# An adaLN block with linear attention and a quantized FFN: four modulation rows computed from split operands

## The diff under test

- Each late row's 512 x 512 block of wmod is split into a high part, which ScalarE copies (`row_high`), and a low part, by VectorE for the first row and by GpSimd for the other three (`row_low`). The parts stand in the buffers of the output projection and of the FFN weight, two by two.
- silu(c) is split too. High parts stand in columns 0 to 3 and low parts in columns 32 to 35 of one 36-column operand in the room of `crow`. A row is then eight matmuls of 36 x 512 in the split type, and VectorE adds the two groups of PSUM rows in two passes (`row_in`).
- `late_row(0)` keeps its place; `late_row(1)` goes from behind vv(0, 2) to behind kk(1, 0). Transposes, FFN weight parts and chunk sums change places in the queues, as the diff shows. The FFN weight's first block goes ahead of chunk 2's sums, and the sign step of ga goes ahead too.
- The third input load goes ahead of the fourth late block of wmod, and the loads wait for low parts instead of rows.

```diff
@@ -137,6 +137,10 @@
         MOD_ROWS = (GA, GB, SB, CB1)
+
+        STC = 36
+        st_hl = crow[:, 0:KB * STC].rearrange("p (k c) -> p k c", c=STC)
+        ROW_HL = ((wp_hi, wp_lo), (wd_hi, wd_lo), (wp_hi, wp_lo), (wd_hi, wd_lo))
         MOD_ROOM = ((2, wof), (5, misc), (3, wof), (4, xr))
@@ -153,8 +157,8 @@
             sem, ("casa_ok", "casa_cp", "col_ok", "ca1_ok", "sa_ok", "saw_ok", "saw_cp", "bias_ok", "bias_cp"))
-        row_ok, row_cp, row_up, rows_fin, wd_q, wd_t, wd_cp, wds_ok, wd_hi_ok, wd_lo_ok = map(
-            sem, ("row_ok", "row_cp", "row_up", "rows_fin", "wd_q", "wd_t", "wd_cp", "wds_ok", "wd_hi_ok", "wd_lo_ok"))
+        rhi_ok, rlo_ok, st_ok, row_lo, row_ok, row_cp, row_up, rows_fin, wd_q, wd_t, wd_cp, wds_ok, wd_hi_ok, wd_lo_ok = map(
+            sem, ("rhi_ok", "rlo_ok", "st_ok", "row_lo", "row_ok", "row_cp", "row_up", "rows_fin", "wd_q", "wd_t", "wd_cp", "wds_ok", "wd_hi_ok", "wd_lo_ok"))
@@ -315,15 +319,15 @@
             spill(0)
-            sp.wait_ge(row_ok, 1)
+            sp.wait_ge(rlo_ok, 1)
             load_wmod(2)
+            load_xa(2)
             sp.wait_ge(w_lo_ok, Q_ + 1)
             load_wmod(3)
-            load_xa(2)
             spill(1)
...
             sp.dma_start(rows_dram[:, GB, :], rows[0:NB, GB, :]).then_inc(gb_st, 16)
-            sp.wait_ge(row_ok, 3)
+            sp.wait_ge(rlo_ok, 3)
             sp.dma_start(wof[:, :, :], wo_v).then_inc(wo_ld, 16)
@@ -575,10 +579,15 @@
             def late_row(m):
-                grp, room = MOD_ROOM[m]
-                pe.wait_ge(wmod_ld[grp], 16)
+
+                hi, lo = ROW_HL[m]
+                pe.wait_ge(st_ok, 3)
+                pe.wait_ge(rlo_ok, m + 1)
                 pe.wait_ge(*((hlo_ok, 3), (saw_cp, 2), (saw_cp, 3), (row_cp, 2))[m])
-                mod_row(ROW_BANKS[m], room).then_inc(row_ok, 1)
+                for kb in range(KB):
+                    pe.matmul(ROW_BANKS[m][0:STC, :], st_hl[:, kb, :], hi[:, kb, :], start=kb == 0, stop=False)
+                    last = pe.matmul(ROW_BANKS[m][0:STC, :], st_hl[:, kb, :], lo[:, kb, :], start=False, stop=kb == KB - 1)
+                last.then_inc(row_ok, 1)
@@ -613,21 +622,21 @@
             vv(0, 1)
+            kk(0, 2)
+            vv(0, 2)
             ta(1, 0)
             ta(1, 1)
-            kk(0, 2)
-            vv(0, 2)
-            late_row(1)
+            kk(0, 3)
             ta(1, 2)
             ta(1, 3)
-            kk(0, 3)
             vv(0, 3)
             kk(1, 0)
+            late_row(1)
             vv(1, 0)
...
             kk(1, 1)
+            vv(1, 1)
             shift_columns(Q_)
-            vv(1, 1)
             late_row(2)
@@ -640,13 +649,13 @@
             vv(2, 0)
+            kk(2, 1)
             for kb in range(KB):
                 ffn_weight_columns(kb)
-            kk(2, 1)
             vv(2, 1)
+            kk(2, 2)
             ta(3, 0)
             ta(3, 1)
-            kk(2, 2)
             vv(2, 2)
@@ -871,11 +880,13 @@
                     act.wait_ge(wo_ld, 16)
+                    act.wait_ge(row_ok, 4)
                     when(act, o_done, TT * CB * m)
...
                 act.wait_ge(c_ok, NB)
+                act.wait_ge(row_ok, 4)
                 nc.scalar.activation(crow[:, :], ek[:, :], ACT.Identity).then_inc(chi_ok, 1)
@@ -938,6 +949,13 @@
+            def row_high(m):
+                grp, room = MOD_ROOM[m]
+                act.wait_ge(wmod_ld[grp], 16)
+                if m >= 2:
+                    act.wait_ge(row_ok, m - 1)
+                nc.scalar.activation(ROW_HL[m][0][:, :, :], room[:, :, :], ACT.Identity).then_inc(rhi_ok, 1)
+
             def wd_copy(kb):
@@ -959,16 +978,20 @@
             h_high(0, 3)
+            row_high(0)
             act.wait_ge(bias_cp, 3)
...
             exp_k(0, 1)
+            exp_k(0, 2)
             h_high(1, 0)
             h_high(1, 1)
-            exp_k(0, 2)
+            row_high(1)
             h_high(1, 2)
             h_high(1, 3)
+            row_high(2)
             exp_k(0, 3)
+            row_high(3)
             exp_k(1, 0)
@@ -978,11 +1001,11 @@
             exp_k(2, 0)
+            exp_k(2, 1)
             wd_copy(0)
...
             wd_copy(3)
-            exp_k(2, 1)
             wd_high(3, 0)
@@ -1244,6 +1267,13 @@
         def _(pool):
+            def row_low(m):
+                hi, lo = ROW_HL[m]
+                pool.wait_ge(rhi_ok, m + 1)
+                for kb in range(KB):
+                    last = nc.gpsimd.tensor_tensor(lo[:, kb, :], MOD_ROOM[m][1][:, kb, :], hi[:, kb, :].bitcast(f32), ALU.subtract)
+                last.then_inc(rlo_ok, 1)
+
             def rstd_a(j):
@@ -1299,7 +1329,10 @@
             rstd_a(1)
+            row_low(1)
+            row_low(2)
             rstd_a(2)
+            row_low(3)
             rstd_a(3)
@@ -1685,11 +1718,20 @@
+            def row_low():
+                dve.wait_ge(rhi_ok, 1)
+                nc.vector.tensor_tensor(wp_lo[:, :, :], MOD_ROOM[0][1][:, :, :], wp_hi[:, :, :].bitcast(f32),
+                                        ALU.subtract).then_inc(rlo_ok, 1)
+
             def row_in(m):
                 r = MOD_ROWS[m]
+                by = -1.0 / D if r == CB1 else 1.0
                 dve.wait_ge(row_ok, m + 1)
-                nc.vector.tensor_scalar(rows[0:NB, r, :], ROW_BANKS[m][0:NB, :], 1.0 if r == CB1 else 0.0,
-                                        -1.0 / D if r == CB1 else 1.0, ALU.add, ALU.mult).then_inc(row_cp, 1)
+                nc.vector.tensor_scalar(rows[0:NB, r, :], ROW_BANKS[m][32:32 + NB, :], by, by if r == CB1 else 0.0,
+                                        ALU.mult, ALU.add).then_inc(row_lo, 1)
+                dve.wait_ge(row_lo, m + 1)
+                nc.vector.scalar_tensor_tensor(out=rows[0:NB, r, :], in0=ROW_BANKS[m][0:NB, :], scalar=by,
+                                               in1=rows[0:NB, r, :], op0=ALU.mult, op1=ALU.add).then_inc(row_cp, 1)
@@ -1719,6 +1761,13 @@
             nc.vector.tensor_tensor(st[:, :, :], ct[:, :, :], sg[:, 0, :, :], ALU.mult).then_inc(silu_v, 1)
+            nc.vector.memset(crow[:, :].bitcast(f32), 0.0).then_inc(st_ok, 1)
+            dve.wait_ge(silu_v, 3)
+            dve.wait_ge(st_ok, 1)
+            nc.vector.tensor_copy(st_hl[:, :, 0:NB], st[:, :, :]).then_inc(st_ok, 1)
+            dve.wait_ge(st_ok, 2)
+            nc.vector.tensor_tensor(st_hl[:, :, 32:32 + NB], st[:, :, :], st_hl[:, :, 0:NB].bitcast(f32),
+                                    ALU.subtract).then_inc(st_ok, 1)
             stats_a(0)
@@ -1739,58 +1788,59 @@
             shift_copy(K_)
+            row_low()
             shift_bias(K_, BK, BK1, 0)
+            shift_copy(V_)
+            k_of(0, 0)
+            shift_bias(V_, BV, None, 3)
+            v_of(0, 0)
+            row_in(0)
             stats_a(1)
-            shift_copy(V_)
-            shift_bias(V_, BV, None, 3)
-            k_of(0, 0)
-            row_in(0)
-            v_of(0, 0)
-            norm_a(1)
             k_of(0, 1)
             v_of(0, 1)
-            h_low(1, 0)
-            w_low(Q_)
-            h_low(1, 1)
+            norm_a(1)
             k_of(0, 2)
             v_of(0, 2)
-            row_in(1)
+            h_low(1, 0)
+            h_low(1, 1)
+            w_low(Q_)
             h_low(1, 2)
             h_low(1, 3)
+            away_from_zero(GA, 0)
             k_of(0, 3)
             v_of(0, 3)
+            ffn_weight(0)
             stats_a(2)
             k_of(1, 0)
+            row_in(1)
+            v_of(1, 0)
             norm_a(2)
             shift_copy(Q_)
-            v_of(1, 0)
-            ffn_weight(0)
             k_of(1, 1)
             v_of(1, 1)
-            away_from_zero(GA, 0)
+            away_from_zero(GB, 1)
             shift_bias(Q_, BQ, BQ1, 5)
+            h_low(2, 0)
+            h_low(2, 1)
             ffn_weight(1)
-            away_from_zero(GB, 1)
-            h_low(2, 0)
+            k_of(1, 2)
+            v_of(1, 2)
             row_in(2)
             ffn_weight(2)
-            h_low(2, 1)
-            k_of(1, 2)
-            v_of(1, 2)
-            ffn_weight(3)
             h_low(2, 2)
...
             row_in(3)
+            ffn_weight(3)
             bias_row()
+            k_of(2, 0)
+            v_of(2, 0)
             stats_a(3)
-            k_of(2, 0)
+            k_of(2, 1)
+            v_of(2, 1)
             norm_a(3)
-            v_of(2, 0)
-            k_of(2, 1)
             wd_low(3, 0)
-            v_of(2, 1)
             wd_low(3, 1)
...
```

## What the kernel has to compute

```python
mod = (_silu(c) @ wmod).reshape(4, 6, 1, -1)         # c: 4 x 512, wmod: 512 x 3072
sa, ca, ga, sb, cb, gb = (mod[:, i] for i in range(6))
ga = (2 * (ga >= 0) - 1) * jnp.maximum(jnp.abs(ga), 0.25)
gb = (2 * (gb >= 0) - 1) * jnp.maximum(jnp.abs(gb), 0.25)
h = _layernorm(x) * (1 + ca) + sa
# attention: Q = elu(h@Wq+bq)+1, K = elu(h@Wk+bk)+1, value = h@Wv+bv
# KV = sum_s K*value; Ksum = sum_s K; V = Q*KV / (Q*Ksum + 1e-6)
x = x + ga * gelu(V @ Wo + bo)
h = _layernorm(x) * (1 + cb) + sb
# FFN: h and weight are quantized to fp6 values with one scale per 32 elements
x = x + gb * (dequant(quant(h)) @ dequant(quant(weight)).T + bias)
```

## The kernel as it stood

| | |
|---|---|
| time, median of 3 (lowest, highest) | 1004.44 us (1004.2, 1006.62) |
| profiled execution, its span | 1004.85 us, 1003.0 us |
| TensorE busy | 983.6 us, 98% of the span |
| VectorE, ScalarE, GpSimd busy | 80%, 62%, 39% |
| granted TensorE clock, mean | 0.998 |
| chain that ended last | TensorE 84%, ScalarE 7%, VectorE 4% |
| 1 MB input load, issue to landing | 6.9 us median |
| VectorE, 30-45, 45-60, 60-75, 75-90 us | 12.0, 7.6, 12.2, 13.6 us busy of 15 |
| VectorE, a row from PSUM (4 x 512) | 674 ns |
| VectorE, low part of 128 x 2048 | 2.3 us |

### Its profile

How to read it: one execution, slowest core, us unless ns; L and a number is a source line. 1 busy time by engine, 2 the same in 40 slices (tenths; PEclk the granted TensorE clock), 3 DMA queues, 4 the chain that set the end, 5 groups by cost and what they waited for, 6 DMA issues and landing times.

```text
span 1003.0 us, 13538 instructions
## 1 busy us (share of the span) xinstructions
PE 983.6 (98%) x4524; PEld 793.3 (79%) x4524; DVE 806.4 (80%) x1593; ACT 620.8 (62%) x1046; POOL 389.1 (39%) x344
## 2 busy tenths in 40 slices
PE   6999999999999999999999999999999999999998
PEld 2567888888888888888888888888888787787877
DVE  5668759887969879796987879788787968898886
ACT  3324567656657566565756567475665867978961
POOL 0000332543607154370715436072543733542342
PEclk9999999999999999999999999999999999999999
DMA  8737564614334352363535134363414133274112
GB/s 303 295 126 272 212 232 151 241 35 143 136 116 168 116 177 77 135 231 116 169 116 171 39 140 166 137 252 116 162 39 172 60 117 127 82 252 147 53 54 84
DMA packets 47781, 148.79 MB, mean 148 GB/s; under 512 B 4680, under 2 KB 4680, under 8 KB 37984
## 3 DMA queue, kind: packets, MB, share of 16 engines
q1 hardware_dynamic: 47712, 147.93, 41.3%
HBM read 91.25 MB, written 56.66 MB: 147 GB/s over the span
## 4 chain that ended last, share of the span: by engine, by line
PE 84%; ACT 7%; DVE 4%; issue 3%; DMA 1%; POOL 1%; SPq 0%; ACTq 0%; DVEq 0%; POOLq 0%
PE kvq_ps L411 46%; PE o_ps L411 25%; PE ta_ps L411 3%; PE ta_ps L429 3%; PE tx_ps L515 2%; PE o_ps L548 2%; ACT xr L848 1%; ACT xr L851 1%; DMA wof<-wmod 1%; DMA xa<-x 1%; DVE hu_lo L1527 1%; ACT junk L924 1%; ACT lt L866 0%; ACT ta_ps L900 0%; DVE xr L1519 0%
## 5 line engine op out<-in xcount | busy, mean ns | idle before, releaser
L411 PE MATMUL kvq_ps<-hu_hi,w_hi 128*128 128x512 f32 x512 | 202.5, 395 | 0.3 <-DVE ek L1479 0.3
L411 PE MATMUL kvq_ps<-hu_lo,w_hi 128*128 128x512 f32 x512 | 199.8, 390 | 0.0
L411 PE MATMUL kvq_ps<-hu_hi,w_lo 128*128 128x512 f32 x512 | 199.4, 390 | 0.0
L1259 POOL TENSOR_TENSOR g<-g,rows 128x512 f32<-128x512 f32 x44 | 61.3, 1402 | 244.4 <-ACT g L900 244.4
L411 PEld LDWEIGHTS kvq_ps<-hu_lo,w_hi 128*128 128x128 f32 x512 | 96.1, 188 | 20.4
L411 PEld LDWEIGHTS kvq_ps<-hu_hi,w_hi 128*128 128x128 f32 x512 | 96.2, 188 | 20.0 <-DVE ek L1479 0.7
L411 PEld LDWEIGHTS kvq_ps<-hu_hi,w_lo 128*128 128x128 f32 x512 | 96.2, 188 | 19.1
L848 ACT ACTIVATE xr<-kvq_ps,b_all 128x512 f32<-128x512 f32 x64 | 44.0, 687 | 104.4 <-PE kvq_ps L411 104.3
L1270 POOL TENSOR_TENSOR h<-h,rows 128x512 f32<-128x512 f32 x56 | 76.8, 1371 | 75.9 <-ACT h L913 75.9
L411 PE MATMUL kvq_ps<-hq_hi,w_hi 128*128 128x512 f32 x256 | 101.1, 395 | 1.2 <-DVE xr L1502 0.9
L411 PE MATMUL kvq_ps<-hq_lo,w_hi 128*128 128x512 f32 x256 | 99.9, 390 | 0.0
(11 more groups left out here) (252 smaller groups left out, 2265.8 us busy)
## 6 DMA issues: line engine op xcount, KB each, us to landing
xa<-x SPq DMA_DIRECT2D x16, 1024.0 KB, 6.9
h_spill<-hu_hi SPq DMA_DIRECT2D x16, 1024.0 KB, 8.9
h_spill<-hu_lo SPq DMA_DIRECT2D x16, 1024.0 KB, 11.0
hq_hi<-h_spill SPq DMA_DIRECT2D x16, 1024.0 KB, 4.9
hq_lo<-h_spill SPq DMA_DIRECT2D x16, 1024.0 KB, 7.0
misc<-x SPq DMA_DIRECT2D x64, 256.0 KB, 2.7
out<-g SPq DMA_DIRECT2D x48, 256.0 KB, 2.0
rows<-mod_rows SPq DMA_DIRECT2D x16, 256.0 KB, 4.6
```

Of the source, the lines that this page charges most:

```text
L411: last = pe.matmul(psum, a, b, start=start and m == 0, stop=stop and m == len(parts) - 1)
L1259: nc.gpsimd.tensor_tensor(gt(b)[:, t, :], gt(b)[:, t, :], rows[:, GA, :], ALU.mult).then_inc(gg_ok, 1)
```

## Forecast, written ahead of the run

The prediction took TensorE to bound the kernel where the change acts: 1004.4 us, less 6.8 us saved on four rows, plus 1.4 us of new waits, gave 999.0 us, with a range of 997.0 to 1002.0 us.

## Timing with the edit

About level: a run takes 0.21% less time than it did.

The changed kernel takes 1003.07 us (median of 15 runs, 1001.93 to 1003.76), and the kernel before took 1004.82 us in the same comparison (15 runs, 1003.62 to 1006.62). The ratio is 0.9979, with a 95% interval from 0.9972 to 0.9986. It is faster, but by about 2 us where 5.4 us were forecast, and it lies outside the range of 997.0 to 1002.0 us. The profiled execution has a span of 1001.3 us (1003.0 us before).

A forecast was written before the change was run, and what follows sets the result against it.

The forecast's parts named there:

- TensorE's saving: Four late modulation rows on TensorE: each falls from 3.53 us to eight matmuls of 0.23 us (1.84 us), giving back 6.8 us.
- the term for new waits: Waits newly caused in TensorE's chain by work added on the other engines: 1.4 us charged together.
- two tight places: Fourth high part in ScalarE's queue with VectorE's V bank behind it, and second row's GpSimd part; together charged 1.4 us.
- the second late row's low part from GpSimd: GpSimd's 5.2 us after a 1.9 us copy ends about when TensorE wants it; less than 1 us allowed.
- the V bank ahead of the V product (1, 1): VectorE frees it after ScalarE's fourth high part and block (1, 0) exponentials: from no wait to about 2 us.
- transposes and products only change places: In TensorE's queue, transposes and K and V products are only reordered; no cost was given for them.
- The late load: Load behind an input load; with the GpSimd part it could hold ScalarE and K and V banks over 8 us: about 1006 us.

## Review

### Why the prediction was wrong: the saving came, but the new waits were over three times what it charged

**TensorE's saving came as forecast.** It was said that each of the four late modulation rows would fall from 3.53 us to eight matmuls of 0.23 us, 6.8 us in all. The changed kernel's chain has them at that step. TensorE's busy time fell by 7.3 us, from 983.6 to 976.3 us, but this figure is rough: a kernel with the old row matmuls in the new order had 982.4 us. A better check is the time from the second early modulation row to the first constant row: between that kernel and one with split rows and GpSimd's new work cut down it fell by 6.0 us, with 1.0 us of wait left in the latter. Yet the kernel went only from 1004.82 to 1003.07 us (ratio 0.9979, 0.9972 to 0.9986).

**The step that failed** is the term for new waits. The prediction charged 1.4 us, for two tight places alone: the second late row's low part from GpSimd, and the V bank ahead of the V product (1, 1). TensorE had five new waits of 4.7 us in all. At the two named places they were 0.5 and 1.3 us, not far from the charge, but the second came by another path: it was said to come from ScalarE, behind a late load, and it came from VectorE's own queue, so that the size fits by luck. The other 2.9 us were charged nowhere: 1.5 us for the V bank ahead of the V product (1, 0), and 0.9 and 0.5 us at chunk 3's transposes. The work on VectorE that was merely moved, above all the sign step of ga (the four instructions that push ga away from zero), was not in the sum, and neither was what VectorE and GpSimd cost one another side by side.

**The main cause: VectorE became the limit from 45.7 to 67.3 us, mostly because GpSimd's new subtractions slowed its instructions.** The sign step had been moved ahead of the step that frees the one PSUM bank of V (`v_of`). While GpSimd subtracted (48.15 to 60.48 us), it took 6.1 us, against 2.1 us before. VectorE was busy for 24.4 of 25 us between 45 and 70 us (15.5 before), freed the V bank late, and TensorE waited 1.5 and 1.3 us for it, and 0.5 us for the late GpSimd result: 3.3 us. With GpSimd's three subtractions cut to a quarter each (the rows leave out three quarters of their low terms), and the rest in place, three of the four instructions returned to 0.40, 0.67 and 0.41 us, these waits fell from 3.3 to 1.0 us, and the stretch up to the first constant row (its matmuls start at 168.6 us in the changed kernel) shrank by 2.6 us (kernel time 1001.8 us, ratio 0.9970, 0.9958 to 0.9981). With the new order but unsplit rows, the sign step at the same early place took 2.1 us and TensorE had none of these waits. So the order alone brings none of the 3.3 us, and the order with VectorE's and ScalarE's added work and a quarter of GpSimd's brings 1.0 us; the rest takes GpSimd's subtractions. VectorE has little room even so: with GpSimd cut down it was still busy for 23.1 of those 25 us.

**A second place was missed.** The prediction held that transposes and products only change places. The new order alone, with unsplit rows, took 1005.8 us against 1005.0 us (ratio 1.0011, 1.0002 to 1.0020), and TensorE waits 0.9 and 0.5 us at chunk 3's transposes. Chunk 3's normalization now stands behind `v_of(2, 1)` and runs beside GpSimd's scaling of the FFN weight: it takes 2.89 us in place of 1.92 us. The 0.97 us that it grew by are as much as the first wait, so here too GpSimd may be behind it as well as the order; no run parts the two. The stretch up to the first constant row grew by 1.6 us. Together: -6.8 + 1.6 + 3.3 = -1.9 us, where the traces show 152.1 - 153.9 = -1.8 us.

**The late load** was named as a danger for ScalarE. In the changed kernel ScalarE did wait 4.6 us for it, but its exponentials were done at 62.0 us and VectorE took them up at 64.5 us, so the load was not what ended last. It is next in line: with GpSimd cut down, 1.0 us of wait remained behind it. With the old load order, in a kernel slowed elsewhere, that place's wait fell from 1.1 to 0.4 us and the kernel from 1005.76 to 1003.91 us.

**Moving one step of VectorE's work did little while GpSimd was busy.** With the sign step of ga back at its old place, the kernel took 1002.0 us (ratio 0.9977, 0.9968 to 0.9985), no clear gain on the changed kernel: the FFN weight's first block came into the busy stretch in its place, its last instruction took 1.68 us instead of 0.70 us, and TensorE's wait for the V bank at 67 us grew from 1.3 to 2.2 us.

**What stays open.** The medians alone can't split these parts, as their intervals overlap; the parts are read from the waits and from one profiled execution each. What the second place would gain if wholly mended was not shown: with the normalization moved ahead of `v_of(2, 1)` its first wait went, but the second grew from 0.5 to 1.2 us.

### What to carry to other kernels

When work is moved from a full engine to idle ones, add up the moved work together with what already runs on its new neighbours, at the durations that hold side by side. For GpSimd beside VectorE that means taking such durations from a stretch of the trace where both are busy. A step that is moved early for its data must also be priced in the queue of whoever frees the next PSUM bank; here 4 us more in front of `v_of`, and a late result from GpSimd, brought 3.3 us of waits, about the saving of two rows.

### What the runs showed of the hardware

**VectorE and GpSimd slow one another, but not in every instruction.** Beside GpSimd's subtractions (128 x 512, float32), VectorE's one-input and two-input arithmetic within SBUF grew: 0.41 to 1.35 us, 0.67 to 1.78 us, 0.69 to 1.45 us. Beside GpSimd's scaling, the four instructions of a normalization grew from 1.92 us to 3.80 and 3.88 us. What VectorE reads partly from PSUM kept its time (`k_of` and `v_of` 0.73 to 0.75 us), and so did a reduction (0.68 us) and a reciprocal (0.25 us). GpSimd loses too. VectorE's low part of Wq was under way when GpSimd's first group began; it kept its 2.28 us, and that group took 6.72 us, where the next took 5.65 us. At 67.2 us VectorE's normalization came in between two of GpSimd's subtractions; it took 1.90 us, and the next subtraction 3.09 us instead of 1.3 us:

```profile
47.04 2.28 DVE L1671 TENSOR_TENSOR w_lo<-xr,w_hi 128x2048 fp32r<-128x2048 f32 x1
67.22 1.90 DVE L1485 TENSOR_SCALAR xa<-xa,mva,rsa 128x512 f32<-128x512 f32 x4
67.19 3.09 POOL L1274 TENSOR_TENSOR wd_lo<-xr,wd_hi 128x512 fp32r<-128x512 f32 x1
```

The Trainium skill, in "SBUF — State Buffer", section "SBUF: two separate sides", says that GpSimd shares a port pair with those VectorE instructions that have two SBUF inputs or use a two-port mode, and that whoever starts first keeps it for the whole instruction. The traces agree for two SBUF inputs and in who pays: one VectorE instruction grew by up to 1.1 us, less than one GpSimd instruction of 1.4 to 1.7 us, and where VectorE came first GpSimd paid. Which mode the one-input instructions used, no trace shows.

**After 4.4 us without work TensorE came back at half clock.** After 4.42 us of waiting the granted clock was 0.50, the lower of the two levels (1.2 and 2.4 GHz), until about 104 us, some 5 us later; in the changed kernel, whose waits were 1.5 us at most, it stayed at 1.00 there. So the wait of 4.4 us cost another 2.4 us for the next twelve matmuls. The Trainium skill's "TensorE: Matmul & The Clock Gate", section "What's actually happening", has the same two levels.

**Near 850 us the profiled executions differ on their own.** From 836 to 870 us the granted clock was 0.95 in six of the eight executions and 1.00 in two, whatever had been changed, and one of each kind had a wait of 2.2 or 2.3 us for a load of spilled data. The two are the ones whose mean clock is 1.000, and over all runs of the changed kernel that kind was 0.9 us faster. One profile's span is therefore no finer than a microsecond or two, and a median depends on how many of its runs were of either kind.
